# Two-layer recurrent FFN kernel: chunk exchange through device memory, 1 + tanh in one VectorE step, halves and new orders

### What does this kernel compute?

```python
a = a * decay + ek * v          # scan over t, and the same backwards
b = b * decay + ek
num = nf + nb - ekv + euk * vf
den = df + db - ek + euk
base = sigmoid(r) * (num / maximum(den, 1e-08))
out = base * (0.8 + 0.2 * tf)
# layer 0: h_bitlinear(x, w) = act_quant(fwht(x)) @ weight_quant(w).T
h_bitlinear(silu(gate) * up, w_down)          # fwht over 1024 channels
# layer 1: bit_linear without rotation, rms_norm of silu(gate) * up before w_down
```

### What was edited?

For tiles 1 to 6 the chunks no longer pass through transposes: `hB` is copied unpermuted, SyncE stores it to device memory in two halves, and eight loads bring it back to `hC` with rows and chunks exchanged; the chunk step becomes one matmul of 512 columns. `scale_x` is gone: VectorE's `with_x` computes (tanh + 1) x num in one step for all four sequences, and `mix` multiplies by the amplitude. Most of the one-column scale steps are on GpSimd. For tile 7 the rotated and the normed values are reduced, quantised, transposed, rounded and multiplied in halves. The order of the units, all engines' lists and the PSUM orders are new.

```diff
-UNITS = ((0, 0), (0, 1), (1, 0), (0, 2), (1, 1), (0, 3), (1, 2), (1, 3))
-MIXED_BY_POOL = (5,)
+UNITS = ((0, 0), (0, 1), (0, 2), (1, 0), (0, 3), (1, 1), (1, 2), (1, 3))
+MIXED_BY_POOL = ()
+X_BY_VECTOR = (0, 1, 2, 3)
+SWAPPED = (1, 2, 3, 4, 5, 6)
+HALVED = (7,)
+SCALED_BY_POOL = {"in0": (0, 1, 2, 3, 4, 5, 6, 7), "F": (0, 1, 2, 3, 4, 7), "in1": (0, 1, 2, 3, 5, 7), "H": (1, 2, 3, 4, 5), "facH": (0, 2, 6)}
...
+        swap = nc.dram_tensor("swap", (max(1, len(SWAPPED)), P, IK, P), F32).ap()
...
+            def store_chunks(t, j):
+                n = SWAPPED.index(t)
+                sp.wait_ge(hB_set[j], t + 1)
+                sp.dma_start(swap[n][:, HB * j:HB * (j + 1), :], half(hB[t % 2], j)).then_inc(swap_out[n % 2], 16)
+
+            def load_swapped(t):
+                n = SWAPPED.index(t)
+                sp.wait_ge(swap_out[n % 2], 32 * (n // 2 + 1))
+                if t >= 1:
+                    sp.wait_ge(f_ready[0], t)
+                    sp.wait_ge(f_ready[1], t)
+                for g in range(IK):
+                    sp.dma_start(hC[JG * g:JG * (g + 1)], swap[n].rearrange("(c i) g t -> g i c t", c=IK)[g]).then_inc(swap_in, 16)
...
             def hadamard_chunks(t, j):
                 pe.wait_ge(hT_set[j], t + 1)
-                hadamard(claim_had("b8", t, j), j, hT, had8, b_ready[j])
+                dst = claim_had("b8", t, j)
+                if t in SWAPPED:
+                    MM(dst, had8, half(hT, j).rearrange("p g t -> p (g t)"), start=True, stop=True).then_inc(b_ready[j], 1)
+                else:
+                    hadamard(dst, j, hT, had8, b_ready[j])
...
             def hadamard_within(t, j):
-                pe.wait_ge(hC_set[j], t + 1)
+                if t in SWAPPED:
+                    pe.wait_ge(swap_in, 16 * IK * (SWAPPED.index(t) + 1))
+                else:
+                    pe.wait_ge(hC_set[j], plain(t) + 1)
...
             def with_x(b):
                 dve.wait_ge(cross_set, unit(0, b) + 1)
-                dve.wait_ge(sx_set, b + 1)
-                TT(num_of(unit(0, b)), num_of(unit(0, b)), of_batch(tx_pl, b), ALU.mult).then_inc(wx_set, 1)
+                u = unit(0, b)
+                if b >= 1:
+                    dve.wait_ge(wx_set, b)
+                if b in X_BY_VECTOR:
+                    dve.wait_ge(tx_set, part_of(b) + 1)
+                    STT(num_of(u), of_batch(tx_pl, b), 1.0, num_of(u), ALU.add, ALU.mult).then_inc(wx_set, 1)
...
+            def max_rotated_half(t, j):
+                dve.wait_ge(f_ready[j], t + 1)
+                dve.wait_ge(x1_set, t - 1)
+                RED(sF[t % 2][:, 5 + j:6 + j], had_ps[j], AX_X, ALU.max, apply_absolute_value=True).then_inc(maxF_half[j], 1)
```

More of the change, by code:

```diff
@@ L88, in unit, with plain, handed, scaled_x @@
     return UNITS.index((l, b))
+def plain(t):
+    return sum(n not in SWAPPED for n in range(t))
+def handed(what, t):
+    return t >= 1 and (t in SCALED_BY_POOL[what]) != (t - 1 in SCALED_BY_POOL[what])
+def scaled_x(b):
+    return sum(n not in X_BY_VECTOR for n in range(b))
 def part_of(b):
@@ L168, in adaln_ffn_kernel @@
         sF = [sb(f"sF{i}", [P, 8]) for i in range(2)]
-        sH = [sb(f"sH{i}", [P, 8]) for i in range(2)]
+        sH = [sb(f"sH{i}", [P, 12]) for i in range(2)]
         had_pair = ctx.enter_context(nc.psum_tensor("had_pair", [P, 2 * HALF], F32))
@@ L214, in adaln_ffn_kernel @@
              "y1_ready", "out_set"))
+        swap_out, swap_in = sems("swap_out"), sem("swap_in")
+        maxF_half, qF_half, t3_half, qFT_half, sq_half, maxH_half, qH_half, t4_half, qHT_half = (sems(n) for n in
+            ("maxF_half", "qF_half", "t3_half", "qFT_half", "sq_half", "maxH_half", "qH_half", "t4_half", "qHT_half"))
+        ms_half = sem("ms_half")
         def drained(what, t, j):
@@ L298, in _ @@
             load_weight(5)
-            for t in range(NT):
-                sp.wait_ge(out_set, t + 1)
-                sp.dma_start(out.rearrange("(t p) c -> p t c", p=P)[:, t:t + 1, :], x_pl[:, t:t + 1, :]).then_inc(out_done, 16)
+            store_chunks(1, 0)
+            store_chunks(1, 1)
+            load_swapped(1)
+            store_chunks(2, 0)
+            store_chunks(2, 1)
+            load_swapped(2)
+            store_chunks(3, 0)
+            store_chunks(3, 1)
+            load_swapped(3)
+            store_chunks(4, 0)
+            store_chunks(4, 1)
+            load_swapped(4)
+            store_chunks(5, 0)
+            store_chunks(5, 1)
+            load_swapped(5)
+            store_chunks(6, 0)
+            store_chunks(6, 1)
+            load_swapped(6)
+            write_out(0)
+            write_out(1)
+            write_out(2)
+            write_out(3)
+            write_out(4)
+            write_out(5)
+            write_out(6)
+            write_out(7)
             sp.wait_ge(out_done, 16 * NT)
@@ L408, in dequant, with token_scale, scale_in0, scale_rotated @@
                    ).then_inc(set_, 1)
+            def token_scale(what, sc, t, floor, max_set, scaled):
+                pool.wait_ge(max_set, t + 1)
+                if handed(what, t):
+                    pool.wait_ge(scaled, t)
+                TS(sc[:, 1:2], sc[:, 0:1], floor, 1.0 / 127, ALU.max, ALU.mult).then_inc(scaled, 1)
+            def scale_in0(t):
+                token_scale("in0", s0[t % 2], t, 16 * EPS, max0, sc0)
+            def scale_rotated(t):
+                token_scale("F", sF[t % 2], t, 32 * EPS, maxF, scF)
+            def scale_in1(t):
+                token_scale("in1", s1[t % 2], t, EPS, max1, sc1)
+            def scale_normed(t):
+                pool.wait_ge(rms_set, t + 1)
+                pool.wait_ge(maxHW, t + 1)
+                if handed("H", t):
+                    pool.wait_ge(maxH, t)
+                TS(sH[t % 2][:, 4:5], sH[t % 2][:, 3:4], sH[t % 2][:, 2:3], EPS, ALU.mult, ALU.max).then_inc(maxH, 1)
+            def factor_normed(t):
+                pool.wait_ge(rms_set, t + 1)
+                pool.wait_ge(recH, t + 1)
+                if handed("facH", t):
+                    pool.wait_ge(facH, t)
+                TS(sH[t % 2][:, 7:8], sH[t % 2][:, 5:6], sH[t % 2][:, 2:3], 127.0, ALU.mult, ALU.mult).then_inc(facH, 1)
             def dequant_in0(t):
@@ new lines, in _ @@
+            weight_round(1)
+            cut(0, 1, 0)
+            times_v(3)
+            cut(0, 1, 1)
+            own_v(0, 1)
+            scale_in0(0)
+            add_den(0, 1)
+            scale_in0(1)
+            den_product(0, 1)
+            dequant_in0(0)
+            add_num(0, 1)
+            own_v(0, 2)
+            cross(0, 1)
+            cut(0, 2, 0)
+            dequant_in0(1)
+            weight_round(2)
+            butterfly(1)
+            add_den(0, 2)
+            floor_den(0, 2)
@@ L486, in _ @@
+            den_product(0, 2)
+            add_num(0, 2)
+            scale_in0(2)
+            cross(0, 2)
+            own_v(1, 0)
+            dequant_in0(2)
+            cut(1, 0, 0)
+            butterfly(2)
+            scale_rotated(0)
+            scale_in0(3)
+            add_num(1, 0)
             add_den(1, 0)
-            times_v(3)
-            with_x(1)
             floor_den(1, 0)
-            add_num(1, 0)
-            butterfly(1)
+            dequant_rotated(0)
             den_product(1, 0)
+            cross(1, 0)
@@ L508, in _ @@
+            floor_den(0, 3)
+            scale_rotated(1)
+            own_v(0, 3)
+            den_product(0, 3)
+            add_num(0, 3)
+            dequant_rotated(1)
+            cross(0, 3)
+            scale_in0(5)
+            dequant_in0(5)
+            butterfly(3)
+            scale_rotated(2)
+            cut(1, 1, 0)
+            weight_round(3)
             own_v(1, 1)
             add_den(1, 1)
-            with_x(2)
+            scale_in0(6)
             floor_den(1, 1)
-            dequant_rotated(1)
+            scale_in1(0)
@@ L543, in _ @@
+            scale_rotated(4)
+            dequant_in0(7)
+            weight_round(5)
+            add_den(1, 2)
+            times_ln(0, 1)
+            inverse_rms(0)
+            scale_in1(2)
+            add_num(1, 2)
+            quantise_in1(2)
+            floor_den(1, 2)
+            factor_normed(0)
+            den_product(1, 2)
+            dequant_rotated(4)
             times_ln(1, 0)
-            butterfly(3)
-            floor_den(1, 2)
             times_ln(1, 1)
+            cut(1, 3, 1)
@@ L559, in _ @@
+            dequant_in1(3)
             times_ln(2, 1)
-            dequant_in0(7)
             inverse_rms(2)
-            dequant_rotated(4)
+            cross(1, 3)
+            scale_normed(2)
+            den_product(1, 3)
+            factor_normed(2)
+            quantise_normed(2)
+            times_ln(3, 0)
+            times_ln(3, 1)
+            dequant_rotated(6)
             dequant_normed(2)
-            dequant_rotated(5)
-            times_ln(3, 1)
+            dequant_in1(4)
+            scale_in1(5)
@@ L584, in _ @@
-            dequant_in1(6)
```

(423 more changed lines are left out.)

822 lines of the change are left out of this document (317 added, 505 removed), and 22 rows, old and new, of the table BANKS.

### Where does the old version spend its time?

How to read it: one execution, slowest core, us unless ns; L and a number is a source line. 1 busy time by engine, 2 the same in 40 slices (tenths; PEclk the granted TensorE clock), 3 DMA queues, 4 the chain that set the end, 5 groups by cost and what they waited for, 6 DMA issues and landing times.

```text
span 156.0 us, 3051 instructions
## 1 busy us (share of the span) xinstructions
PE 114.8 (74%) x862; PEld 88.0 (56%) x862; DVE 140.0 (90%) x301; ACT 129.5 (83%) x191; POOL 113.0 (72%) x148
## 2 busy tenths in 40 slices
PE   1010112569899999999989999998899899797173
PEld 1010112424897659895867887585778787553151
DVE  1699999999999999999999999999999789899912
ACT  4799999988989999998999799988975298777620
POOL 0144799999999999999999999991680154575330
PEclk9999999999999999999999999999999999999759
DMA  4999999600000000000000010010000010010001
GB/s 91 396 383 383 384 394 368 210 0 0 2 6 0 0 0 0 6 0 0 4 0 0 2 38 0 2 36 4 0 0 0 4 34 0 34 42 0 34 0 67
DMA packets 7120, 11.40 MB, mean 73 GB/s; under 512 B 576, under 2 KB 5440, under 8 KB 7104
## 3 DMA queue, kind: packets, MB, share of 16 engines
q1 hardware_dynamic: 7024, 11.21, 20.3%
q10 hardware_dynamic: 80, 0.00, 0.0%
HBM read 10.16 MB, written 1.05 MB: 72 GB/s over the span
## 4 chain that ended last, share of the span: by engine, by line
DVE 29%; PE 29%; issue 20%; ACT 9%; POOL 7%; DMA 2%; DVEq 1%; SPq 0%; ACTq 0%; POOLq 0%
PE bank L971 15%; PE had_pair L976 8%; DVE nd L1346 5%; PE bank L966 5%; DVE nd L1354 4%; DVE h_both L1528 2%; DMA k_pl<-fT_dram 2%; POOL hw_both L448 2%; DVE sF L1475 2%; ACT hw_both L755 2%; ACT qF L703 1%; DVE h L1448 1%; DVE rate_ps L1386 1%; DVE xk_pl L1329 1%; ACT sg L678 1%
## 5 line engine op out<-in xcount | busy, mean ns | idle before, releaser
L1354 DVE TENSOR_TENSOR_SCAN nd<-rate_ps,nd 128x256 f32<-128x256 f32 x32 | 20.9, 672 | 0.2
L448 POOL TENSOR_TENSOR hw_both<-h_both,lnw_sb 128x512 f32<-128x512 f32 x12 | 15.3, 1275 | 5.9 <-DVE h_both L1528 5.6
L962 PE MATMUL bank<-wsum,ones 128*128 128x1 f32 x12 | 3.1, 325 | 20.7 <-ACT wg L642 7.2
L976 PE MATMUL had_pair<-const_sb,hC 128*128 128x128 f32 x128 | 17.4, 279 | 0.7 <-DVE hB L1462 0.5
L976 PE MATMUL had_pair<-const_sb,hT 128*128 128x128 f32 x128 | 17.4, 279 | 0.0
L976 PEld LDWEIGHTS had_pair<-const_sb,hC 128*128 128x128 f32 x128 | 15.7, 192 | 1.6 <-issue 1.5
L976 PEld LDWEIGHTS had_pair<-const_sb,hT 128*128 128x128 f32 x128 | 15.8, 191 | 1.4 <-issue 0.5
L962 PEld LDWEIGHTS bank<-wsum,ones 128*128 128x128 f32 x12 | 2.9, 291 | 21.2 <-issue 21.1
L315 POOL TENSOR_TENSOR ekv_pl<-ek_pl,k_pl 128x512 f32<-128x512 f32 x4 | 5.7, 1415 | 9.7 <-DVE ek_pl L1325 9.7
L1386 DVE RECIPROCAL rate_ps<-dprod 128x256 f32<-128x256 f32 x7 | 12.2, 1745 | 0.0
L1528 DVE SCALAR_TENSOR_TENSOR h_both<-bank,s,sg 128x512 f32<-128x512 f32 x16 | 11.9, 743 | 0.3 <-PE bank L971 0.2
(11 more groups left out here) (135 smaller groups left out, 399.7 us busy)
## 6 DMA issues: line engine op xcount, KB each, us to landing
stage<-w0g_dram SPq DMA_DIRECT2D x1, 1024.0 KB, 5.5
stage<-w0u_dram SPq DMA_DIRECT2D x1, 1024.0 KB, 9.2
stage<-w0d_dram SPq DMA_DIRECT2D x1, 1024.0 KB, 12.6
hw_both<-w1g_dram SPq DMA_DIRECT2D x1, 1024.0 KB, 14.3
h_both<-w1u_dram SPq DMA_DIRECT2D x1, 1024.0 KB, 11.6
x_pl<-x_dram SPq DMA_DIRECT2D x1, 1024.0 KB, 13.9
stage<-w1d_dram SPq DMA_DIRECT2D x1, 1024.0 KB, 12.0
out_dram<-x_pl SPq DMA_DIRECT2D x8, 128.0 KB, 1.7
```

The lines of the kernel that those rows point to most:

```text
L448: TT(hw[t % 2][:, cols(j)], h1[t % 2][:, cols(j)], lnw_sb[:, cols(j)], ALU.mult).then_inc(hw_set[j], 1)
L976: last = MM(dst[:, g * P:(g + 1) * P], src[:, HB * j + g, :], matrix, start=True, stop=True)
L1354: nc.vector.tensor_tensor_scan(rows, decay[:, l, kk, b:b + 1].to_broadcast([P, T]), rows, 0.0, ALU.mult, ALU.add).then_inc(back_set[m], 1)
```

### What were the times without the change?

| | |
|---|---|
| median of 3 runs | 157.34 us (157.15 to 158.53) |
| profiled execution: time, span | 157.79 us, 156.0 us |
| TensorE busy | 114.8 us (74%) |
| VectorE busy | 140.0 us (90%) |
| ScalarE busy | 129.5 us (83%) |
| GpSimd busy | 113.0 us (72%) |
| chain that ended last | VectorE 29%, TensorE 29%, issue 20%, ScalarE 9%, GpSimd 7%, DMA 2% |

### Did it help?

Change in run time: -4.8%.

The kernel after takes 150.24 us (median of 4 runs, 150.03 to 151.24) against 157.94 us before (median of 4): a ratio of 0.9515, 95% interval 0.9478 to 0.9551. Its profiled execution has a span of 148.5 us, 7.5 us shorter than before.

What follows compares the result with a forecast made beforehand. VectorE was taken to bound the middle, with a chain of single waits at the end. 157.3 - 5 (VectorE's work) - 1.5 (halving tile 7) + 1 (device memory) = about 151.8, stated as 151.5 us, range 147 to 157.

Steps and rivals of the forecast that it cites:

- VectorE loses about 5 us: VectorE, where it is nearly always busy: its work falls by about 5 us, most of which should reach the end.
- The scale steps: VectorE: 20 scales at 137 ns and 8 of layer 1's small steps at 203 ns go to GpSimd, 4.4 us.
- the copies: VectorE: three chunk copies at 683 ns go with the transposes back, 2.0 us.
- Three more products with x and one more mix: VectorE: these come back, estimated at 0.7 us each from copies of the same shape, 2.8 us.
- The rearranged steps: VectorE: halves and rearranged roundings, multiplies and sums, worth about 1.5 us net, an estimate.
- rearranged sums: VectorE: the sums among the halves and rearranged steps estimated together at about 1.5 us net.
- The product's price of 0.7 us: VectorE: each added product with x estimated at 0.7 us, from chunk copies of the same shape.
- TensorE and ScalarE, both with slack: TensorE loses 12 groups of four transposes, ScalarE nine copies of 0.6 us; both were said to have slack.
- 1 us given back: Way through device memory: a tile's turn just fits the tiles' spacing, so about 1 us is added to the time.
- The turn of a tile: Tiles 1 to 6: loads about 7.3 us, with the Hadamard step 9.2 us, against tiles about 10.4 us apart.
- The strongest counter-case: SyncE's loads: turn 11 us or more, tiles 1 to 6 line up, about 162 us; slower by over 1% 0.16.
- Halving tile 7 shortens the tail by about 1.5 us: Tail of the kernel: halving tile 7 should shorten the waits there by about 1.5 us.

### Why the prediction held, and where its reasons did not

The forecast was 151.5 us, from 147 to 157; 150.24 us was measured. Direction and range are right. Two terms of the sum are not, one thing is missing from it, and as their errors partly cancel, some of the closeness is luck.

**Main cause.** No single part makes the gain of 7.7 us, and VectorE's lighter load is only a third of it (2.5 us, 140.0 to 137.5 us busy). The parts and the new orders make it together. Taken out of the new kernel one at a time, the scale steps on GpSimd are worth 6.8 us (157.06), the exchange through device memory 5.0 us (155.27), (1 + tanh) in one step 3.9 us (154.16) and the halves 1.3 us (151.53, an interval that overlaps). These sum to 17.0 us, and all four taken out together cost 16.3 us, so within the new orders they nearly add up. The new orders without any of them take 166.53 us, 8.5 us more than the old kernel. In the old orders the kernel with the scale steps on GpSimd alone takes 1.078 times as long as the old kernel, with the exchange alone 1.109 times (medians 170.74 and 177.24 us). The wait that went away with the new orders is the one for whoever took the work over: with the scale steps moved in the old orders VectorE waited 14.1 us for GpSimd at its reciprocals, and with the exchange in the old orders TensorE waited 15.9 us for loads (in an execution of 179.59 us). In the new kernel the two are 0.3 and 0.7 us.

**"VectorE loses about 5 us": it lost 2.5.** The scale steps (4.2 us when put back) and the copies were sized rightly. Three more products with x and one more mix were put at 2.8 us; the two groups grew by 4.4 us (0.7 to 4.2, and 2.0 to 2.9). The rearranged steps, put at 1.5 us saved, saved about 0.6, since a sum and difference of layer 0 that moved to VectorE, hidden in "rearranged sums", cost 2.0 us. The product's price of 0.7 us, taken from a copy out of PSUM, fits a product that nothing delays (the old kernel's one such product on VectorE took 0.695 us). What it left out is that the product reads two SBUF operands and is delayed by a step of GpSimd that is already running. From the timeline of the new kernel, three of its four products and GpSimd beside them (start us, duration us):

```profile
14.34 2.94 POOL L388 TENSOR_TENSOR ekv_pl<-ek_pl,k_pl 128x512 f32<-128x512 f32 x2
16.51 1.31 DVE L1608 SCALAR_TENSOR_TENSOR nd<-tx_pl,nd 128x512 f32<-128x512 f32 x1
...
44.70 1.29 POOL L402 TENSOR_TENSOR own<-xk_pl,k_pl 128x512 f32<-128x512 f32 x1
45.03 1.52 DVE L1608 SCALAR_TENSOR_TENSOR nd<-tx_pl,nd 128x512 f32<-128x512 f32 x1
...
65.12 1.27 POOL L451 TENSOR_TENSOR nd<-nd 128x512 f32<-128x512 f32 x1
66.43 0.69 DVE L1608 SCALAR_TENSOR_TENSOR nd<-tx_pl,nd 128x512 f32<-128x512 f32 x1
```

The product takes 1.31 and 1.52 us where GpSimd started first, ending 0.54 and 0.56 us after GpSimd's step (at 17.28 and 45.99), and 0.69 us where that step has just ended. That the two engines contend stands in the Trainium skill too: GPSIMD Engine Reference, section Specifications, has GpSimd's SBUF interfaces shared with VectorE and in contention with VectorE instructions of two SBUF inputs. These lines agree.

**"TensorE and ScalarE, both with slack": wrong.** Their relief was put at nothing because VectorE was the fuller engine. In the old order that fits: TensorE was busy 38.1 of the 40 us from 70 to 110, and VectorE was idle for only 0.83 us. In the new order it does not: with the transposes put back VectorE stands idle for 3.05 us there instead of 0.81. So the exchange, put at 2.0 us of VectorE's copies less 1 us given back, is worth 5.0 us. How much of that is the relief stays open: with the transposes back VectorE had 3.1 us more idle time over the span, not all of it for these engines, and 2.6 us more work.

The turn of a tile was sized too long: one issue takes 0.43 us in the median, not 0.7, so a tile's loads take about 3.6 + 2.5 = 6.1 us and not 7.3. The strongest counter-case, tiles lining up behind SyncE, did not come about: TensorE waited for loads only once, 0.7 us. The spacing that this turn had to fit, 10.4 us, stood on no row; in the old kernel VectorE reduced the transformed tiles in pairs, 6.2 to 20.0 us apart.

What the prediction did not ask is how long a tile's chunks are away: copied, stored, loaded. With the exchange in the old order TensorE got tile 2's chunks back 10.8 us after the end of the tile's chunk step (its Hadamard matmul across the chunks), and tile 4's after 9.6 us. It asked for tile 2's, for the Hadamard step within the chunks, after 5.3 us and for tile 4's after 9.4, so it waited 5.5 and 0.15 us. These are the end of tile 2's chunk step and the start of its step within chunks, then those of tile 4:

```profile
67.64 1.08 PE L1057 MATMUL had_pair<-hT,const_sb 128*128 128x512 f32 x2
79.53 2.08 PE L1018 MATMUL had_pair<-const_sb,hC 128*128 128x128 f32 x8 [5.52 <-DMA hC<-swap]
...
99.02 1.02 PE L1057 MATMUL had_pair<-hT,const_sb 128*128 128x512 f32 x2
109.62 1.16 PE L1018 MATMUL had_pair<-const_sb,hC 128*128 128x128 f32 x8 [0.15 <-DMA hC<-swap]
```

The new order asks 9.8 to 10.9 us after the chunk step, which just fits; for tile 2 after 9.8:

```profile
54.44 1.10 PE L1184 MATMUL had_pair<-hT,const_sb 128*128 128x512 f32 x2
...
65.30 1.05 PE L1145 MATMUL had_pair<-const_sb,hC 128*128 128x128 f32 x8
```

The Trainium skill has the rule to issue a DMA early, compute, and wait for it late, in DMA: Bandwidth & Descriptors, section Rules for kernel authors. The pair 0.7 us (new order) and 15.9 us (old order) of waiting agrees.

**"Halving tile 7 shortens the tail by about 1.5 us": right in size.** From layer 0's last addition to layer 1's last the traces have 17.2 us with halves and 18.8 without.

**What the sum left out** is idle time. All of VectorE's saving was expected where VectorE is full; in fact 4.7 of the 7.5 us are idle time lost behind 110 us (9.3 to 4.6 us). Layer 0's last addition comes at 128.7 instead of 136.6 us, 7.9 us earlier, and the part behind it is no shorter than before (17.2 against 16.8 us); the halves only won back what the rest of the change had added there. VectorE's last additions per layer in the old kernel (min/median/max ns, first and last start us):

```profile
L1493 DVE SCALAR_TENSOR_TENSOR x_pl<-bank,sF,x_pl x8: 457/475/485, 59.7 to 136.6; 128x256 f32<-128x256 f32 x8
L1571 DVE SCALAR_TENSOR_TENSOR x_pl<-bank,sH,x_pl x8: 473/478/486, 91.2 to 153.4; 128x256 f32<-128x256 f32 x8
```

Two errors partly cancel: VectorE's saved work was put 2.5 us too high, and its saved idle time (1.5 us by halves less 1 us given back, against 5.0 measured) 4.5 us too low.

What stays open: how much of each cost is my placing of the steps put back in the new orders, or of the moved steps in the old ones, since none of these lists was arranged anew. A better placing in the old orders might make a part pay alone; no run tried that. And no run has the old parts in an order made for them other than the kernel before.

### What carries over to other kernels?

When engines follow written lists, look, for each step moved to another engine, whether the lists put other work between its producer and its user; here, where they were left as they were, the saving turned into a wait several times as long (VectorE relieved by 2.5 us of work, 14.1 us waited). So read both VectorE's busy time and its idle time: two kernels here have the same 137.5 us of work and spans of 148.5 and 167.8 us. And an engine at 95% busy beside the bounding one may cost nothing in one order and make the other wait in the next (VectorE idle 0.83 us in the old order, 3.05 us in the new one with the transposes put back).

### What was not expected of the hardware?

Whether VectorE's product of 128 x 512 float32 (two SBUF operands) is delayed by GpSimd went in these traces by which of the two started first. It took 0.69 us where GpSimd had just ended, and 1.31 to 1.52 us where GpSimd's step was running already. Where the product started first, 0.09 us ahead of GpSimd's rounding of a weight, it kept its 0.68 us:

```profile
35.14 0.68 DVE L1608 SCALAR_TENSOR_TENSOR nd<-tx_pl,nd 128x512 f32<-128x512 f32 x1
```

```profile
35.23 2.44 POOL L383 TENSOR_SCALAR stage<-stage,winv 128x2048 f32<-128x2048 f32 x1
```

There GpSimd paid: the rounding took 2.44 us, where the kernel before had a mean of 1.97, and the kernel with tile 7 whole 1.97 where this rounding began after the product's end. It is not a matter of two operands alone. Behind VectorE's own rounding, which has one tensor operand and started 0.12 us earlier, GpSimd's took 2.98 us:

```profile
18.06 1.27 DVE L1513 TENSOR_SCALAR stage<-stage,winv 128x2048 f32<-128x2048 f32 x1
18.18 2.98 POOL L383 TENSOR_SCALAR stage<-stage,winv 128x2048 f32<-128x2048 f32 x1 [0.91 <-DVE wdq L1509]
```

SyncE's issue of one transfer took from 0.30 to 1.30 us for the same 64 KB, median 0.43.
